# Depthwise convolution of a Mamba-style mixer moved from VectorE into accumulating in-projection matmuls

## What was changed

The convolution weights are put in a row per tap, broadcast to all partitions and multiplied into the x, B and C columns of the in-projection weights by GpSimd: WC has 4 x 384 columns. T gets 3 zero columns ahead of each sequence. An x/B/C block is then four matmuls over T shifted by 3, 2, 1 and 0 tokens, accumulated in the bank IN, and ScalarE evicts it with Silu and the bias. The buffers xin, cv and sg go away, and most expert weights are loaded right after the first loads. The order of the blocks changes.

```diff
-        EARLY = [[], [], [], [(0, 4)]]
-        FILL = [[(1, 2)], [(0, 3)], [(2, 0)], [(2, 1)]]
-        CONV = [[(1, 1)], [(1, 2)], [], [(2, 0)]]
-        GATE = [[(1, 0)], [(1, 1)], [(1, 2)], []]
+        EARLY = [[(1, 0)], [], [], [(0, 4)]]
+        FILL = [[(1, 1)], [(1, 2)], [(0, 3)], []]
...
@@ sync
                 if g == 3:
                     sp.dma_start(WM[:, :], mixer_w).then_inc(s_wm, 16)
+                    sp.dma_start(WC[:, :], conv_rows.broadcast_to([P, TAPS * CC])).then_inc(s_rows, 16)
...
+            for e in range(0, E, 4):
+                load_experts(WU, wup, e, 4)
+            for e in range(0, EARLY_E, 4):
+                load_experts(WD, wdown, e, 4)
             sp.dma_start(bup[:, :], bias_up).then_inc(s_bias, 16)
...
             sp.wait_ge(s_post, 2 * GROUPS)
-            for e in range(0, E, 3):
-                (WU and WD, 3 experts at a time)
+            load_experts(WD, wdown, EARLY_E, E - EARLY_E)
@@ gpsimd
+            for k in range(TAPS):
+                w = WC[:, k * CC:(k + 1) * CC]
+                pool.tensor_tensor(w, w, wm("win", DI, DI + CC), ALU.mult).then_inc(s_wc, 1)
...
-                pool.tensor_tensor(xc[g % 2][CB[j]], cv[g % 2][CB[j]], sg[n % 2], ALU.mult).then_inc(s_xc, 1)
@@ vector
-            def conv(g, j):
-                ...
-                for k in range(TAPS):
-                    i = xin[j][:, (g % BG) * GW + k:(g % BG) * GW + k + GW]
-                    w = wm("conv_w", 4 * j + k, 4 * j + k + 1)
-                    if k == 0:
-                        v.tensor_scalar(o, i, w, wm("conv_b", j, j + 1), ALU.mult, ALU.add).then_inc(s_conv, 1)
-                    else:
-                        v.wait_ge(s_conv, 4 * n + k)
-                        v.scalar_tensor_tensor(o, i, w, o, ALU.mult, ALU.add).then_inc(s_conv, 1)
@@ scalar, evict_in
-                    act.copy(xin[CB[j]][:, c:c + GW], src).then_inc(s_ev, 1)
+                    act.activation(xc[g % 2][CB[j]], src, ACT.Silu, bias=wm("conv_b", CB[j], CB[j] + 1)).then_inc(s_ev, 1)
...
-                act.activation(sg[n % 2], cv[g % 2][CB[j]], ACT.Sigmoid).then_inc(s_sig, 1)
@@ tensor, project_in
+                if j < 3:
+                    pe.wait_ge(s_wc, TAPS)
+                    for k in range(TAPS):
+                        i = pe.matmul(IN[:, :], WC[:, k * CC + CB[j] * P:k * CC + (CB[j] + 1) * P],
+                                      tokens(g * GW, GW, back=LEAD - k), start=(k == 0), stop=(k == TAPS - 1))
+                    i.then_inc(s_in, 1)
+                    return
```

More of the change, by code:

```diff
@@ L34 @@
 TAPS = 4
+LEAD = TAPS - 1
+CC = 384
 RING = 6
@@ L45 @@
 LN_EPS, RMS_EPS, FF_EPS = 1e-5, 1e-5, 1e-6
-MIXER_COLS = [("win", 642), ("wout", 256), ("conv_w", 12), ("conv_b", 3), ("rms_w", 2),
+MIXER_COLS = [("win", 642), ("wout", 256), ("conv_b", 3), ("rms_w", 2),
               ("dt_bias", 2), ("a_log", 2), ("d_skip", 2), ("a_param", 1)]
@@ L64, with build @@
 LATER_AT, LATER_N = columns(LATER_COLS)
-def build(nc, u, mixer_w, later_w, wup, wdown, bias_up, bias_down, out):
+def build(nc, u, mixer_w, conv_rows, later_w, wup, wdown, bias_up, bias_down, out):
     with ExitStack() as ctx:
@@ L77, in build, with tokens @@
         A = sb("A", [P, TILES * D])
-        T = sb("T", [P, TOKENS])
+        T = sb("T", [P, TOKENS + BATCH * LEAD])
         F = sb("F", [P, 6 * TOKENS])
+        WC = sb("WC", [P, TAPS * CC])
         NX = A
+        def tokens(start, n, back=0):
+            lo = start + LEAD * (start // SEQ + 1) - back
+            return T[:, lo:lo + n]
         WM = sb("WM", [P, MIXER_N])
@@ L121, in carve @@
             return F[:, at[0] - n:at[0]]
[L123 to L126, removed]
+        EARLY_E = 8
+        carve(E * HID + EARLY_E * HID)
         xc = [[carve(GW) for _ in range(3)] for _ in range(2)]
@@ L280, in build @@
         s_ev = sem("s_ev")
-        s_conv = sem("s_conv")
-        s_sig = sem("s_sig")
-        s_xc = sem("s_xc")
+        s_wc = sem("s_wc")
+        s_rows = sem("s_rows")
         s_c0 = sem("s_c0")
@@ L394, in build @@
         CB = [2, 0, 1]
-        EARLY = [[], [], [], [(0, 4)]]
-        FILL = [[(1, 2)], [(0, 3)], [(2, 0)], [(2, 1)]]
-        CONV = [[(1, 1)], [(1, 2)], [], [(2, 0)]]
-        GATE = [[(1, 0)], [(1, 1)], [(1, 2)], []]
+        EARLY = [[(1, 0)], [], [], [(0, 4)]]
+        FILL = [[(1, 1)], [(1, 2)], [(0, 3)], []]
         LATE = {29: [("T", 0), ("T", 1)], 30: [("T", 2), ("T", 3)], 31: [("logits", 0)]}
         BLOCKS = GROUPS * 5 + BG + 1
-        block_order = [(0, 0), (0, 1), (0, 2), (1, 0), (1, 1)]
+        block_order = [(0, 0), (0, 1), (0, 2)]
         for g_ in range(GROUPS):
@@ L409, in build, with evicted @@
         assert len(block_order) == BLOCKS
+        def evicted(g, j):
+            return block_order.index((g, j)) + 1
         def carried(table, g, c):
@@ L430, in _, with load_experts @@
                              zt[:, :].unsqueeze(1).broadcast_to([P, HT_ * D // 512, 512])).then_inc(s_zf, 16)
+            def load_experts(dst, src, e, n):
+                sp.dma_start(dst[:, e * HID:(e + n) * HID].rearrange("p (e n) -> p e n", e=n),
+                             src[e:e + n].rearrange("e p n -> p e n")).then_inc(s_wup, 16)
+            for e in range(0, E, 4):
+                load_experts(WU, wup, e, 4)
+            for e in range(0, EARLY_E, 4):
+                load_experts(WD, wdown, e, 4)
             sp.dma_start(bup[:, :], bias_up).then_inc(s_bias, 16)
@@ L435, in _ @@
             for g in range(GROUPS):
-                sp.wait_ge(s_xc, 3 * g + 1)
+                sp.wait_ge(s_ev, evicted(g, 0))
                 if g >= 2:
@@ L533, in _ @@
             pool.wait_ge(s_const, N_CONST)
-            for j in range(3):
-                pool.memset(xin[j][:, 0:TAPS - 1], 0.0).then_inc(s_zero, 1)
+            for b in range(BATCH):
+                pool.memset(tokens(b * SEQ, LEAD, back=LEAD), 0.0).then_inc(s_zero, 1)
+            pool.wait_ge(s_wm, 16)
+            pool.wait_ge(s_rows, 16)
+            for k in range(TAPS):
+                w = WC[:, k * CC:(k + 1) * CC]
+                pool.tensor_tensor(w, w, wm("win", DI, DI + CC), ALU.mult).then_inc(s_wc, 1)
             pool.wait_ge(s_const, N_CONST)
@@ L566, in gated @@
             def gated(g):
-                pool.wait_ge(s_ev, block_order.index((g, 4)) + 1)
+                pool.wait_ge(s_ev, evicted(g, 4))
                 if g >= 1:
@@ L576, in _ @@
             make_diag(1)
-            for j in range(3):
-                silu(0, j)
             decayed_c(0)
@@ L585, in _ @@
                     decayed_c(k + 1)
-                for gj in carried(GATE, g, c):
-                    silu(*gj)
                 if c == GT - 1:
@@ L641, in _ @@
             pool.wait_ge(s_gs, 4 * BG)
-            pool.tensor_tensor(G[1][0], T[:, SEQ:2 * SEQ], G[1][0], ALU.mult).then_inc(s_xg, 1)
+            pool.tensor_tensor(G[1][0], tokens(SEQ, SEQ), G[1][0], ALU.mult).then_inc(s_xg, 1)
             pool.wait_ge(s_xg, 1)
@@ L792, in _ @@
                                    negA[:, :].unsqueeze(1).broadcast_to([P, TILES, 2]), ALU.mult, ALU.mult).then_inc(s_sp, 1)
-            v.wait_ge(s_zero, 3)
             v.wait_ge(s_const, N_CONST)
-            def conv(g, j):
[L798 to L803, removed]
-                for k in range(TAPS):
-                    i = xin[j][:, (g % BG) * GW + k:(g % BG) * GW + k + GW]
-                    w = wm("conv_w", 4 * j + k, 4 * j + k + 1)
-                    if k == 0:
-                        v.tensor_scalar(o, i, w, wm("conv_b", j, j + 1), ALU.mult, ALU.add).then_inc(s_conv, 1)
-                    else:
-                        v.wait_ge(s_conv, 4 * n + k)
-                        v.scalar_tensor_tensor(o, i, w, o, ALU.mult, ALU.add).then_inc(s_conv, 1)
             def front(k):
@@ L905, in _ @@
             v.memset(ST[0][:, P:DI], 0.0).then_inc(s_upd, 1)
-            for j in range(3):
-                conv(0, j)
             front(0)
-            conv(1, 0)
             for k in range(TILES):
@@ L913, in _ @@
                     front(k + 1)
-                for gj in carried(CONV, g, c):
-                    conv(*gj)
                 back(k)
@@ L1018, in _ @@
             v.wait_ge(s_bias, 32)
-            v.wait_ge(s_wup, 16 * 8)
+            v.wait_ge(s_wup, 16 * 6)
             v.wait_ge(s_et, 1)
@@ L1114, in lru @@
                     v.wait_ge(s_gs, 2 * BG)
-                    step(v.tensor_tensor(G0, T[:, 0:SEQ], G0, ALU.mult))
+                    step(v.tensor_tensor(G0, tokens(0, SEQ), G0, ALU.mult))
                 settle()
@@ L1332, in norm @@
                         act.wait_ge(s_tr[r][b], g)
-                        act.activation(T[:, k * GW:(k + 1) * GW], PB[k % 2][:, :], ACT.Copy).then_inc(s_T[r][b], 1)
+                        act.activation(tokens(k * GW, GW), PB[k % 2][:, :], ACT.Copy).then_inc(s_T[r][b], 1)
             def normalise_result(e, b, rooted=False):
@@ L1360, in evict_in @@
```

(43 more changed lines are left out.)

## The computation

```python
zxbcdt = einsum('bld,ed->ble', u, in_proj_w)       # u: layer-normed input, 642 outputs
z, x, B_part, C_part, dt = split(zxbcdt, [256, 256, 64, 64, 2])
dt = softplus(dt + dt_bias)
xBC = concat([x, B_part, C_part])                  # 384 channels
conv = depthwise_causal_conv(xBC, conv_w, taps=4)  # 3 zeros padded on the left
xBC = silu(conv + conv_b)
x_c, B_c, C_c = split(xBC)
...                                                # scan over time, state 128 x 64 per head, 2 heads
y = y + D * x_s;  y = y * rsqrt(mean(y*y) + eps) * rms_w * sigmoid(z)
return einsum('bld,ed->ble', y, out_w)
# then: layer norm, residual, and a top-3-of-12 mixture of experts (128 -> 512 -> 128, gelu)
```

## Where the time went without the edit

| | |
|---|---|
| median of 3 runs | 930.07 us |
| profiled execution, time / span | 930.3 us / 928.4 us |
| granted TensorE clock, mean | 0.78 |
| busy PE / DVE / ACT / POOL | 574.9 / 547.1 / 361.5 / 348.9 us |
| DVE L811, taps 2 to 4, x72 | 69.6 us |
| PE L1624, in-projection, x80 records | 56.5 us |
| DMA | 52.79 MB |

### Its profile

One profiled execution on the slowest core, in us unless ns is written; L12 is line 12 of the kernel. 1 busy time (PEld: TensorE's weight loads), 2 busy tenths in 40 slices (PEclk: granted clock), 3 DMA queues, 4 the chain that ended last, 5 costly groups with the idle time before them and its releaser, 6 DMA issues.

```text
span 928.4 us, 15274 instructions
## 1 busy us (share of the span) xinstructions
PE 574.9 (62%) x3366; PEld 461.6 (50%) x3367; DVE 547.1 (59%) x1582; ACT 361.5 (39%) x966; POOL 348.9 (38%) x359
## 2 busy tenths in 40 slices
PE   2777988887888705099999999768711003010063
PEld 2634655555556604099999999668601001010042
DVE  3177688889573463344444444446179279998541
ACT  5431232224344343055555555448651027322022
POOL 1033444344362167777300377820088712100000
PEclk9995599999587755589999999979865557555565
DMA  9500000000000521133322244211011201021000
GB/s 325 205 6 6 7 7 1 7 6 7 1 6 1 218 93 54 57 118 114 96 62 68 82 119 115 65 33 50 21 37 38 53 9 46 25 65 46 3 1 3
DMA packets 61904, 52.79 MB, mean 57 GB/s; under 512 B 7908, under 2 KB 50948, under 8 KB 61860
## 3 DMA queue, kind: packets, MB, share of 16 engines
q1 hardware_dynamic: 38340, 31.69, 10.6%
q0 software_dynamic: 6240, 12.73, 4.7%
q10 hardware_dynamic: 17280, 7.87, 3.0%
HBM read 24.91 MB, written 26.28 MB: 55 GB/s over the span
## 4 chain that ended last, share of the span: by engine, by line
PE 21%; POOL 19%; issue 12%; DVE 12%; ACT 2%; DMA 2%; ACTq 0%; DVEq 0%; POOLq 0%; SPq 0%
POOL F L615 11%; PE PB L1751 8%; PE PB L1764 8%; POOL slots_x L605 5%; DVE st L681 1%; DVE F L1127 1%; POOL F L624 1%; DVE A L737 1%; POOL A L630 1%; ACT A L1307 1%; PE PB L1742 1%; DVE F L1161 1%; DVE X L741 1%; DVE v L1202 1%; DVE i L1206 1%
## 5 line engine op out<-in xcount | busy, mean ns | idle before, releaser
L1472 ACT ACTIVATE HB<-PB,bup 128x128 f32<-128x128 f32 x480 | 136.7, 370 | 111.3 <-PE PB L1751 52.3
L615 POOL DMA_INDIRECT F<-slots_y,posu x96 | 103.9, 1083 | 163.6 <-DMA slots_y<-YT 135.0
L1751 PE MATMUL PB<-XGT,WUB 128*128 128x128 f32 x960 | 133.3, 283 | 16.7 <-DVE WUB L1032 16.3
L1764 PE MATMUL PB<-F,HB 128*128 x960 | 134.7, 284 | 0.1
L1751 PEld LDWEIGHTS PB<-XGT,WUB 128*128 128x128 f32 x960 | 120.2, 197 | 20.7 <-DVE WUB L1032 19.2
L1764 PEld LDWEIGHTS PB<-F,HB 128*128 128x128 f32 x960 | 118.6, 194 | 4.4 <-issue 3.1
L605 POOL DMA_INDIRECT slots_x<-A,posu x96 | 95.6, 996 | 44.8 <-issue 29.0
L1032 DVE COPY WUB<-F 128x512 f32 x120 | 55.5, 462 | 67.8 <-PE PB L1751 48.8
L1042 DVE TENSOR_TENSOR YT<-PB,bdown 128x128 f32<-128x128 f32 x120 | 35.0, 291 | 71.1 <-PE PB L1764 63.8
L1594 PE MATMUL PB<-ident,A 128*128 128x128 f32 x64 | 16.3, 412 | 96.6 <-ACT A L1307 96.6
L811 DVE SCALAR_TENSOR_TENSOR F<-F,WM 128x512 f32<-128x512 f32 x72 | 69.6, 967 | 2.6
(11 more groups left out here) (292 smaller groups left out, 1185.8 us busy)
## 6 DMA issues: line engine op xcount, KB each, us to landing
slots_x<-zt SPq DMA_DIRECT2D x2, 3840.0 KB, 20.3
XG<-slots_x SPq DMA_DIRECT2D x120, 64.0 KB
slots_y<-YT ACTq DMA_DIRECT2D x120, 64.0 KB
F<-wup SPq DMA_DIRECT2D x4, 768.0 KB, 9.4
F<-wdown SPq DMA_DIRECT2D x4, 768.0 KB, 10.9
X<-u SPq DMA_DIRECT2D x8, 256.0 KB, 5.2
x_scratch<-X SPq DMA_DIRECT2D x2, 1024.0 KB, 5.1
out<-A SPq DMA_DIRECT2D x8, 256.0 KB, 2.3
```

Of the source, the lines that this page charges most:

```text
L615: pool.indirect_dma_start(RG[:, (t * TOPK + k) * D:(t * TOPK + k + 1) * D], None, slots_y[0:(h + 1) * HT_ * P, :], bass.IndirectOffsetOnAx ...
L1472: m = act.activation(HB[i % 3][:, c * P:(c + 1) * P], PB[2 + i % 3][:, c * P:(c + 1) * P], ACT.Gelu, bias=bup[:, bass.ds(e * HC + c, 1)])
L1751: m = pe.matmul(PB[2 + i % 3][:, c * P:(c + 1) * P], WUB[i % 2][:, c * P:(c + 1) * P], XGT[i % 2][:, :], start=True, stop=True)
L1764: m = pe.matmul(b, HB[i % 3][:, c * P:(c + 1) * P], WD[:, bass.ds(e * HID + c * D, D)], start=(c == 0), stop=(c == HC - 1))
```

## Measured

The kernel now needs 0.85% more time.

Over 20 runs each, the changed kernel takes 937.95 us (median, 927.82 to 948.54) and the kernel before 933.55 us (920.61 to 951.11). The ratio is 1.0085 with a 95% interval of 1.0047 to 1.0124: slower, by 0.85% or about 8 us, clear of noise but well under 2%. The ratio compares only executions outside a slower state that some executions of either kernel fall into, so it is larger than the 1.0047 of the two medians. The profiled execution of the changed kernel has a span of 939.1 us against 928.4 us and a mean granted clock of 0.805 against 0.780.

A forecast was written before the change was run, and what follows sets the result against it. The prediction took TensorE to set the pace in the mixer, with VectorE not far behind. From 930 us it added 24 for matmuls, 20 for low-clock taps, -25 for fewer low-clock stretches and 5 at the start: 954 us, range 934 to 982.

The forecast's parts named there:

- TensorE sets the pace, and a packed group takes 30.3 us instead of 26.8: Mixer: nine more 512-column matmuls per group on TensorE, +3.5 us per group, about +24 us for seven groups.
- +20 us for taps that run in it: Mixer: taps at the low clock cost about twice as much; with a third of 63 there, about +20 us.
- -25 us because there is less of it: Mixer: fewer low-clock stretches, since TensorE has fewer idle gaps; 25 us saved, an estimate and the least certain term.
- The start: +5 us: Start: three four-tap blocks in turn through one PSUM bank, first shifted C copy queued behind weight transfers; +5 us.
- The expert weights bring nothing: Experts: they wait for the chain through GpSimd's scatters until 389.78, not weights, so early loading brings nothing.
- strongest way to the other side: Mixer: denser TensorE keeps full clock throughout, only packed work counts; about 938 us, within 2% (chance of that outcome 0.36).

## Looking back

### Why the loss came, and why it was forecast three times too large

**The main cause.** Moving the taps to TensorE puts 72 more 512-column matmuls on it, 0.87 us each, and takes a chain off VectorE for which TensorE had been waiting. Each half was measured alone. Four matmuls per block in the kernel before cost +3.2% (961.68 us against 933.31); leaving three of the four taps out on VectorE gained 3.0% (906.63 us). They nearly cancel. What is left is 0.85%, and about half of it or more is the switching of function tables between Silu and Sigmoid: when ScalarE evicts everything with one function, the changed kernel takes 933.79 us instead of 937.95, 0.9991 of the kernel before instead of 1.0085. The trace shows TensorE's wait between a group's two blocks for z at 1.47 us instead of 0.69 in six groups, and the group of four tiles at 31.6 us instead of 30.8, about 4 us in all.

**TensorE sets the pace, and a packed group takes 30.3 us instead of 26.8.** Right in mechanism, a little low in size: 24 us forecast for seven groups, about 29 measured. At full clock the group went from 27.1 to 27.5 us to 31.3 to 31.6 us, and TensorE's idle time in the loop fell from 33.1 to 13.3 us. The forecast closed all gaps; one of those that stayed open is the one with the table load, which it hadn't seen. That TensorE alone set the pace before was too strong: in the full-clock row it was read from VectorE was busy for 25.73 us and TensorE for 25.19, and the run with three taps left out shows that it held TensorE back.

**Low clock: +20 us for taps that run in it, -25 us because there is less of it.** This is the step that failed: -5 us forecast, about -17 us found (the loop's 11.7 us less the 29 of its groups at full clock). The term that was wrong is the first. It let a third of the 63 added matmuls run at the low clock. Of the 21 four-tap blocks behind the start only one met it, for half of its length, and took 5.40 us instead of 3.60, so the term is about 2 us, not 20:

```profile
217.22 5.40 PE L1596 MATMUL PB<-T,WC 128*128 128x512 f32 x8
...
226.91 3.60 PE L1596 MATMUL PB<-T,WC 128*128 128x512 f32 x8
```

That leaves about -19 us for the second term, not far from its -25: the time at the low level in the loop fell from about 85 to about 43 us. The two terms were set independently, although fewer low-clock stretches also mean fewer taps in them.

Before, TensorE stood idle for 4.07 us at the start while VectorE worked off taps; the granted clock is 0.50 to 0.59 from there to 110 us, while TensorE is busy nearly all the time. In the timeline of the kernel before:

```profile
74.38 0.77 PE L1660 MATMUL PB<-F 128*128 128x128 f32 x2 [4.07 <-DVE F L847]
```

In the changed kernel no such gap is left there, and the clock is full up to 210 us. With the taps left out on VectorE and TensorE's work unchanged, this gap is gone too; the durations in that run are those of the low clock until 84.5 us and of the full clock from there to 207 us. With VectorE's taps kept and more matmuls there is a gap of 2.29 us, and a window at 0.61 behind it. The Trainium skill, in "TensorE: Matmul & The Clock Gate", section "HAM oscillation — how this bites in real kernels", describes waits between pieces of work after which the next piece starts at the low clock; the row with 4.07 us agrees, with 0.77 us behind the wait for matmuls that take 0.46 us at full clock. What the change won at the start it lost in part at the end: its last group takes 38.2 us at a clock of 0.57, before 30.7 us at 0.78. The clock fell there behind a wait of 1.05 us for GpSimd, as the same pair of matmuls shows, with 0.70 us in one tile and 1.17 us in the next, behind the wait:

```profile
279.88 0.70 PE L1610 MATMUL PB<-F,ones 128*128 128x256 f32 x2
...
285.61 1.17 PE L1610 MATMUL PB<-F,ones 128*128 128x256 f32 x2 [1.05 <-POOL F L561]
```

Why it fell there and stayed low, in a stretch in which TensorE was busy for 34.4 of 38.2 us, isn't settled: with one function for all evictions the same wait took 1.20 us, and the clock stayed full for 16 us more.

**The start: +5 us.** Wrong. Three four-tap blocks do follow each other through one bank, but the second and third ran at full speed, 3.70 us for four matmuls, where a block of one matmul took 2.08 us before, at half speed, and VectorE's and GpSimd's share of the first blocks fell away. The first tile's output matmul starts at 64.1 us instead of 65.6, so -1.5 us, and the copy of the C rows wasn't held up by the weight loads.

**The expert weights bring nothing.** Nothing contradicts it: with all of them loaded after the mixer the changed kernel took 1.0111 of the kernel before, against 1.0085, but the interval of that run allows 1% either way.

**The sum.** Forecast for the loop, the clock and the start: 24 + 20 - 25 + 5 = 24 us. In the two traces: 29 + 2 - 19 - 1.5, about 10 us, where the -19 is what the other terms leave over; the spans differ by 10.7 us, and over all runs it is 8 us. The forecast's strongest way to the other side, a clock that stays full through the mixer and 938 us, has the number that was measured, 937.95 us, but not by its reason: the clock did not stay full, it was at the low level for about 43 us of the loop.

**The unseen term.** The diff has Silu and Sigmoid in turns on one engine. The Trainium skill, in "ScalarE: Activation LUTs", section "Table sets: the hidden batching unit", says to batch calls by table set; this trace agrees, since there is a load of 1.28 us at each turn, and the kernel before has loads in its loop only around its few square roots and the first Sigmoid after them. Of the 15 loads at these turns in the loop, 19.3 us of ScalarE, only those between the two z blocks, which share a PSUM bank, reach TensorE, in six groups.

### What to carry to other kernels

When work moves from a waiting engine to the one that sets the pace, price both halves apart: the added work at the engine's own rate, and the idle time it can fill, which is bounded by what that engine idles now: here nine matmuls of 7.8 us lengthened a group by 4.1 us, and the rest filled gaps. Count idle time on TensorE at more than its length, since the work behind it may run at the low clock: with the blocks in another order 1.77 us of waiting in a group cost about 4.7 us. And look in a diff for functions that take turns on ScalarE; here a table load cost time only where a waiting engine stood behind it, with a PSUM bank that must be read before it is written again.

### What the runs showed of the hardware

- The clock can fall after short waits, and doesn't always. A wait of 1.77 us in each group was followed by a low stretch, in the group looked at about 7 us of it (two 10 us windows at 0.78 and 0.88). Of the six waits of 1.47 us in the changed kernel one was followed by a fall, at 210 us. A wait of 1.05 us was followed by the fall at 285 us.
- Low stretches had very different lengths while TensorE was busy nearly all the time: 30 us at 0.50 with TensorE busy for 9.3 to 10 of every 10 us (80 to 110 us in the kernel before), but only about 10 us at 210 us in the changed kernel.
- A table load starts right behind the operation ahead of it, at 206.87 us where that ends at 206.86, and the eviction starts at 208.17, 1.30 us later: no more than the load itself is seen.
- At the start the granted clock of the windows and the durations disagree: the kernel before shows 1.00 from 40 to 60 us, while its 512-column matmuls take 2.08 us, as they do in the stretch at 0.50. With three taps left out on VectorE the disagreement lasts until 84.5 us.
- The kernels with four matmuls per block had full-clock durations by about 50 us (3.70 us for four); with one matmul per block they came later, at 60 us in the changed kernel with one tap.
- With TensorE full, VectorE's higher busy share cost little: 31.64 us per group with its taps, and 30.81 without them and without the table load.
